# Gates stage of a graph network: variance constant to GpSimd, odd tiles' normalisation to ScalarE, first transpose moved behind the last attention product

**Trace summary.** How to read it: one execution, slowest core, us unless ns; L and a number is a source line. 1 busy time by engine, 2 the same in 40 slices (tenths; PEclk the granted TensorE clock), 3 DMA queues, 4 the chain that set the end, 5 groups by cost and what they waited for, 6 DMA issues and landing times. The chain is left out here.

```text
span 1044.9 us, 15795 instructions
## 1 busy us (share of the span) xinstructions
PE 981.1 (94%) x5652; PEld 795.2 (76%) x5652; DVE 601.5 (58%) x1272; ACT 312.8 (30%) x892; POOL 61.9 (6%) x114
## 2 busy tenths in 40 slices
PE   7999998999999999986699985999999999999997
PEld 4777676999999999984466653666997557878785
DVE  8887897999999999996222225552111112332331
ACT  2444344366565566422011111221111112210100
POOL 2000000000000000111122210000000000000000
PEclk9999998999999999989799996999999999999999
DMA  6000011011111111017572237115100005000002
GB/s 157 2 1 1 6 50 26 25 38 37 36 48 48 49 36 36 14 45 256 169 254 91 91 151 207 45 44 190 46 1 1 1 1 143 5 30 29 22 9 61
DMA packets 39570, 65.29 MB, mean 62 GB/s; under 512 B 21010, under 2 KB 24862, under 8 KB 39384
## 3 DMA queue, kind: packets, MB, share of 16 engines
q1 hardware_dynamic: 36873, 54.13, 16.7%
q0 software_dynamic: 2080, 10.23, 3.0%
q10 hardware_dynamic: 559, 0.16, 0.1%
HBM read 47.74 MB, written 16.76 MB: 62 GB/s over the span
## 5 line engine op out<-in xcount | busy, mean ns | idle before, releaser
L989 PE MATMUL O<-X,masks 125*125 125x264 f32 x1200 | 282.1, 335 | 2.9 <-DVE masks L1209 2.9
L986 PE MATMUL O<-X,CSR 125*125 125x132 f32 x1080 | 246.6, 228 | 0.0
L989 PEld LDWEIGHTS O<-X,masks 125*125 125x125 f32 x1200 | 224.0, 189 | 3.1 <-issue 3.1
L1209 DVE SCALAR_TENSOR_TENSOR masks<-a2b,NA,CSR 125x375 fp32r<-125x375 f32 (+1 forms) x360 | 212.3, 645 | 9.4 <-PE O L989 6.7
L986 PEld LDWEIGHTS O<-X,CSR 125*125 125x125 f32 x1080 | 207.5, 192 | 0.0
L1929 DVE SCALAR_TENSOR_TENSOR UL<-pw,dinv,UH 125x768 fp32r<-125x768 f32 x20 | 20.4, 1018 | 110.1 <-ACT UH L1852 110.1
L1709 PE MATMUL pw<-W 128*125 128x384 f32 x240 | 80.7, 494 | 1.0 <-ACT W L1845 1.0
L432 PE MATMUL pc<-ohs_a,ohd 125*125 125x512 f16 x375 | 77.8, 346 | 1.7 <-DVE ohs_a L637 1.6
L1709 PE MATMUL pw<-region,xr_or_h 128*125 128x384 f32 x240 | 77.6, 486 | 0.0
L1709 PEld LDWEIGHTS pw<-region,xr_or_h 128*125 128x125 f32 x240 | 45.1, 188 | 32.1
L1709 PEld LDWEIGHTS pw<-W 128*125 128x125 f32 x240 | 45.0, 191 | 31.8 <-issue 2.8
(11 more groups left out here) (244 smaller groups left out, 1403.6 us busy)
## 6 DMA issues: line engine op xcount, KB each, us to landing
a2b<-a_rows SPq DMA_DIRECT2D x12, 610.4 KB
W<-in_L_ffn_W SPq DMA_DIRECT2D x4, 1152.0 KB, 6.5
WM<-in_L_ffn_W SPq DMA_DIRECT2D x4, 1152.0 KB, 9.3
xr_or_h<-in_x SPq DMA_DIRECT2D x10, 336.0 KB
XH<-in_x SPq DMA_DIRECT2D x12, 280.0 KB
z_rows<-region SPq DMA_DIRECT2D x10, 336.0 KB
region<-y_rows SPq DMA_DIRECT2D x10, 336.0 KB
x_rows<-xr_or_h SPq DMA_DIRECT2D x10, 336.0 KB
```

The source lines that it names most:

```text
L986: nc.tensor.matmul(O[0:P, bank, d - d0, 2 * DP:4 * DP], CSR[:, s, d * P:(d + 1) * P], X[:, buf, s, 4:6, :].rearrange("p k d -> p (k d)"), ...
L989: ins = nc.tensor.matmul(O[0:P, bank, d - d0, 0:4 * DP], kept, X[:, buf, s, 0:4, :].rearrange("p k d -> p (k d)"), start=s == 0, stop=s == ...
L1209: nc.vector.scalar_tensor_tensor(masks[:, s, 0:(d1 - d0) * P], a2b[:, buf, d0 * P:d1 * P], NA1[:, s, bass.ds(h, 1)], CSR[:, s, d0 * P:d1 * ...
```

**Starting point.**

- median of 3 runs: 1049.97 us (1049.43 to 1051.14)
- the profiled execution's own time: 1046.74 us
- its span: 1044.9 us
- PE / PEld busy: 981.1 us (94%) / 795.2 us (76%)
- DVE / ACT / POOL busy: 601.5 us (58%) / 312.8 us (30%) / 61.9 us (6%)

**Reference program.**

```python
x = x + _L0_gnn_ref(_layernorm(x), src, dst, W, attn_l, attn_r, W_res)
z = _layernorm(x)                     # (x - mean) / sqrt(var + 1e-5)
gate_logits = z @ Wg + bg             # 768 -> 4
top = argmax(gate_logits)             # picks the expert of each node
y = gelu(z @ W1[top] + b1[top]) @ W2[top] + b2[top]
x = x + y
...
```

**Change tried.** GpSimd now adds the constant itself, right after VectorE's aggregate, and then takes the power. For odd tiles it also forms the negated mean and multiplies it with the result, and ScalarE normalises the tile as `scale * x + bias`; VectorE normalises even tiles only. TensorE finishes the last attention group without a break and transposes tile 0 behind it. In the last part of the kernel the reloaded rows are waited for tile by tile, not by pairs.

```diff
@@ GpSimd
+                def inverse_deviation_of(pool, t):
+                    answered[0] += 1
+                    pool.wait_ge(s_rq, answered[0])
+                    x, one = rstd[:, t:t + 1], s_pool
+                    nc.gpsimd.tensor_scalar(x, mv[:, t:t + 1, 1], EPS, None, ALU.add).then_inc(one, 1)
+                    if t % 2:
+                        nc.gpsimd.tensor_scalar(low_mean[:, t // 2:t // 2 + 1], mv[:, t:t + 1, 0], -1.0, None,
+                                                ALU.mult).then_inc(one, 1)
+                    pool.wait_ge(one, t + 1 + 2 * (t // 2) + t % 2)
+                    ins = nc.gpsimd.tensor_tensor(x, x, minus_half[:, 0:1], ALU.pow)
+                    if t % 2:
+                        ins.then_inc(one, 1)
+                        pool.wait_ge(one, t + 2 * (t // 2) + 3)
+                        ins = nc.gpsimd.tensor_tensor(shift[:, t // 2:t // 2 + 1], low_mean[:, t // 2:t // 2 + 1], x, ALU.mult)
+                    ins.then_inc(s_ra, 1)
...
                 for t in range(NT):
-                    answer_inverse_sqrt(pool, rstd[:, t:t + 1])
+                    inverse_deviation_of(pool, t)
@@ TensorE
-                    pe.wait_ge(s_z3, t + 1)
+                    pe.wait_ge(s_z3[t % 2], t // 2 + 1)
...
-                                if last and g == JOBS - 1 and s == TURN_AT:
-                                    pe.wait_ge(s_ev, JOBS * h + JOBS + 1)
-                                    turn_z(0)
...
-                    head(H - 1, 1, last=True)
+                    head(H - 1, 1)
+                    pe.wait_ge(s_ev, JOBS * H + 1)
+                    turn_z(0)
                     gates_of_tiles()
@@ ScalarE
+                def z_of(t):
+                    act.wait_ge(s_ra, first_asked + t)
+                    nc.scalar.activation(ZA[:, t, :], XR[:, t, :], ACT.Identity, bias=shift[:, t // 2:t // 2 + 1],
+                                         scale=rstd[:, t:t + 1]).then_inc(s_z3[1], 1)
+
                 def gates_of_tiles():
                     for t in range(1, NT):
+                        if t % 2 == 0:
+                            z_of(t + 1)
                         copy_zt(t)
                         copy_gates(t - 1)
                     copy_gates(NT - 1)
...
                     head(H - 1, 1, last=True)
+                    z_of(1)
                     copy_zt(0)
                     evict(H - 1, 1, 2)
                     gates_of_tiles()
@@ VectorE
-                    ch(nc.vector.bn_aggr(mv[:, t, :], stats[:, t, :]))
-                    ch(nc.vector.tensor_scalar(rstd[:, t:t + 1], mv[:, t:t + 1, 1], EPS, None, ALU.add))
-                    return ask_inverse_sqrt(dve)
+                    asked[0] += 1
+                    nc.vector.bn_aggr(mv[:, t, :], stats[:, t, :]).then_inc(s_rq, 1)
+                    return asked[0]
...
-                    dve.wait_ge(s_ra, asked_at)
-                    nc.vector.tensor_scalar(ZA[:, t, :], XR[:, t, :], mv[:, t, 0:1], rstd[:, t:t + 1],
-                                            ALU.subtract, ALU.mult).then_inc(s_z3, 1)
+                    if t % 2 == 0:
+                        dve.wait_ge(s_ra, asked_at)
+                        nc.vector.tensor_scalar(ZA[:, t, :], XR[:, t, :], mv[:, t, 0:1], rstd[:, t:t + 1],
+                                                ALU.subtract, ALU.mult).then_inc(s_z3[0], 1)
@@ last part
-                            sp.dma_start(XR[lo:hi, t, :], x2_t[lo:hi, t, :]).then_inc(s_back[t // 2], 16)
+                            sp.dma_start(XR[lo:hi, t, :], x2_t[lo:hi, t, :]).then_inc(s_rows[t], 16)
...
-                        dve.wait_ge(s_back[t // 2], 64)
+                        dve.wait_ge(s_rows[t], 96)
```

More of the change, by code:

```diff
@@ L701, in _ @@
                     nc.vector.reduce_sum(deg[:, NT - 1:NT], last_deg[:, :], AX_X)
-        JOBS, TURN_AT = len(GROUPS), 7
+        JOBS = len(GROUPS)
         quick, slow, slow_count, slow_sum = ExitStack(), ExitStack(), ExitStack(), ExitStack()
@@ L718, in program @@
         s_ev, s_evf = sem("sums_in_sbuf"), sem("sums_added")
+        s_pool = sem("deviation_steps")
         s_rec, s_nrm, s_free = sem("inverse_sums"), sem("rows_scaled"), sem("first_buffer_done")
@@ L807, in program @@
         b1r = in_side(3740, 128, NEXP * MH)
+        shift, low_mean = in_side(3868, NB), in_side(3876, NB)
         ones16 = in_side(3676, 63).bitcast(F16)[:, 0:P]
@@ L836, in program @@
         s_wg, s_b1, s_b1t, s_c3 = sem("gate_w_in"), sem("moe_b1_in"), sem("moe_b1_turned"), sem("constants3")
-        s_z3, s_zt3 = sem("z3_ready"), sem("z3_transposed")
+        s_z3, s_zt3 = [sem("z3_even_ready"), sem("z3_odd_ready")], sem("z3_transposed")
         s_ztc3, s_g3 = sem("z3t_copied"), sem("gates_done")
@@ L844, in program @@
         s_gc3, s_gt3 = sem("gates_copied"), sem("gates_turned")
+        first_asked = asked[0] + 1
         with nc.Block() as block:
@@ L900, in _ @@
                 for t in range(NT):
-                    sp.wait_ge(s_z3, t + 1)
+                    sp.wait_ge(s_z3[t % 2], t // 2 + 1)
                     for lo, hi in SHARES:
@@ L970, in quickly, with head @@
                     pe.sem_inc(s_mf, NT)
-                    def head(h, buf, last=False):
+                    def head(h, buf):
                         pe.wait_ge(s_xn, h + 1)
@@ L1639, in program @@
             pw = ps(s6, "pw6", [128, 2, 2, BANK])
-            s_back = [sem(f"x2_back{b}") for b in range(NB)]
             s_gw2, s_raw, s_bp = sem("gcn_w2_in"), sem("ffn_raw_in"), sem("ffn_bias_in")
```

**Predicted.** The prediction took TensorE to bound the gates stage and its entry. Its terms, 2.7 + 0.95 - 1.7, gave about 2.0 us gained and a forecast of 1048.0 us, range 1045.4 to 1050.8 us.

**After the run.** The edit hardly moved the run time (-0.37%).

| | before | after |
|---|---|---|
| median | 1048.76 us (10 runs, 1046.29 to 1051.14) | 1045.57 us (10 runs, 1042.07 to 1046.58) |
| profiled execution's own time | 1046.74 us | 1046.32 us |
| its span | 1044.9 us | 1044.6 us |

The ratio of the times is 0.9963, with a 95% interval of 0.9949 to 0.9977: 0.37% faster, 2.4 to 5.3 us of 1049. The change helps, and by more than the forecast of 2.0 us: 3.2 us by the medians, 3.9 us by the ratio.

The account below looks back on a forecast made before the run.

Parts of the forecast that it names:

- The first gate product near 461.4 us, 2.7 us earlier: Entry of the gates stage: from tile 1's statistics at 456.5, TensorE's first gate product comes near 461.4 us, 2.7 us earlier.
- the stop that the new order takes out: Last attention group: TensorE's 3.02 us wait for normalised tile 0 goes, and the remaining products end near 457.
- VectorE relieved is worth 0.95 us: Gates stage: VectorE, relieved of about 5 us of work, no longer stops TensorE, 0.95 us gained.
- The clock falls ahead of the first gate cycle: TensorE has little to do between 457 and 460.6; first gate cycles run some 5 us at the lower level, 1.7 us lost.
- The clock fell from 1.00 to 0.50 at the stop of the kernel before: Last attention group before the change: after TensorE's 3.02 us stop the granted clock falls from 1.00 to 0.50 for 5.2 us.
- GpSimd might become the pace, 1052.5 us: Gates stage, slower case: GpSimd takes over 5 us per tile pair against TensorE's 4.74; about 1052.5 us, chance of slower 0.11.
- The tile-by-tile wait in the last part saves nothing: Last part of the kernel: waiting tile by tile saves nothing, since VectorE waits for products there.

**Why the prediction had the direction right and the gain too small.**

The main cause of the gain is one small step taken off VectorE: with only the addition of the constant moved to GpSimd, and the rest as before, the kernel ran at 0.9964 of the time before (1045.24 against 1049.27 us), the whole change at 0.9963 and, timed a second time, 0.9958. VectorE paced the gates stage (here the time from tile 0's first statistics to the start of the last gate product, 31.76 us before). A tile took it 2.19 us before and 1.72 us with the constant moved. Tile 6 is written behind the statistics of tiles 0 to 7, eight such steps at 0.47 us, 3.8 us, and its transposes came 3.78 us sooner (18.51 instead of 22.29 us after the first statistics). The same step also brought TensorE into the stage sooner: it stopped for tile 0 in the last attention group for 2.08 us instead of 3.02, its clock stayed at the full level behind that stop, and the first gate product started 3.82 us sooner (6.59 instead of 10.41 us after the first statistics). The early entry alone gave nothing: with only TensorE's order changed the first gate product came 3.47 us sooner, and tile 6 no sooner (22.27 us).

- **The first gate product near 461.4 us, 2.7 us earlier.** Right in its number by luck: 461.36 us, against 464.16 before. Two misses cancel in it. The chain through GpSimd and ScalarE ended at 460.00, 0.6 us sooner than forecast, since VectorE came to tile 1 sooner and GpSimd's four operations took 1.78 us rather than 2.2; and the lower clock already cost 0.6 us of that product's lead (tile 1's transposes 1.43 us instead of 0.83).
- **The 2.7 us were put down to the stop that the new order takes out. This step failed.** With only TensorE's order changed the first gate product came 3.47 us sooner in the stage, the last one 1.59 us later, and the time did not move (ratio 1.0003, 0.9993 to 1.0013): TensorE waited 0.92, 1.31, 2.34 and 2.00 us for VectorE instead. With only the stop put back into the changed kernel the stage was even 1.61 us shorter (27.28 against 28.89 us). A lead at the start of a stage is no gain while another engine paces it.
- **VectorE relieved is worth 0.95 us.** The wait of 0.95 us is gone, and as a wait of TensorE it was read rightly. As the worth of VectorE's relief it was far too small: it is what remained of VectorE's lateness behind TensorE's own late start, which VectorE caused too. Moved alone, the constant shortened the stage by 3.78 us, so most of what the prediction credited to the removed stop belongs here.
- **The clock falls ahead of the first gate cycle, some 5 us at the lower level, 1.7 us lost.** Right in kind, and near in price: the slow stretch lasted 3.8 us (460.00 to 463.76), and with 16 extra transposes in the pause the clock stayed at 1.00 and the time from tile 1's transposes to tile 2's fell from 3.76 to 2.14 us, 1.6 us. But 0.6 us of it lay ahead of the first gate product, whose measured lead of 2.85 us already held it, and only 1.0 us behind it. That is the mis-sized term in the sum. From the first to the second gate product it was 3.19 us instead of 2.17, 1.02 us lost, and from there to the last 18.14 instead of 19.18 us, 1.04 us gained: 2.85 + 1.04 - 1.02 makes the measured 2.87 us, where 2.7 + 0.95 - 1.7 made 1.95.
- **The clock fell from 1.00 to 0.50 at the stop of the kernel before.** The two windows given for it read 0.89, in the 3.00 us that the stop nearly fills, and 0.50 behind it. The 1.00 is that of the attention products ahead of the stop (a window of before: length, busy time by engine, granted clock, DMA share, GB/s):

```profile
450.00:454.80 4.80, 4.76 (x42) 4.56 (x40) 4.53 (x12) 1.23 (x4) 0.00 (x0) 1.00 0.01 3
```

- **GpSimd might become the pace, 1052.5 us.** It did not: its four operations for tile 1 took 1.78 us together, and all six for tiles 2 and 3 took 3.34 us (458.15 to 461.49), where the prediction's slower case had over 5 us and TensorE takes 4.74 for two tiles.
- **The tile-by-tile wait in the last part saves nothing.** The traces agree: each of the ten tiles' rows that VectorE finishes there waits for TensorE's products, 79.4 us in all before and 79.3 after, and TensorE's own wait for these rows is 1.7 us in both. This part was not run by itself.

What the other two parts of the change do in the stage: from the constant moved alone (27.98 us), ScalarE's normalising of odd tiles brings it to 27.28 us while the stop is kept, and the new order then brings it to 28.89 us, as it leaves TensorE a pause of 2.26 us behind which the clock falls. In a kernel in which VectorE normalises all tiles the order makes no difference (27.97 against 27.98 us). In the whole time these kernels are within the intervals of one another (0.9964 for the constant moved alone, 0.9951 with ScalarE's share, 0.9963 with the new order too, 0.9965 with the new order and all tiles on VectorE), so only the traces rank them, and there is one trace of each kernel, two of the changed one.

Of the 2.87 us of the stage 2.42 reach the first gather (496.98 against 499.40 us). The first store of an expert tile comes 3.09 us sooner (522.06 against 525.15): the first product of the expert stage took 6.02 us instead of 6.78 in this pair of executions. Later parts scatter: from the first transpose of the graph convolutions' part to the end it was 413.1 us in the trace before and 415.9 after, with TensorE's code there unchanged. Of these 2.8 us 1.3 lie in the first product there (6.92 instead of 5.63 us) and 1.5 behind the last one, where the output is stored (from the start of TensorE's last 24 products to the end 12.3 us before and 13.8 after; with the constant moved alone, and the last part as before, it was 13.8 too). So the measured 3.2 to 4.4 us of the medians and ratios fit the stage's 2.9 to 3.2 us within the interval, and whether a part beyond it is real stays open.

```profile
504.03 6.02 PE L1539 MATMUL ph<-W,region 128*128 x12 [1.31 <-DVE region L1606]
```

That line is of after. The line of before:

```profile
506.36 6.78 PE L1509 MATMUL ph<-W,region 128*128 x12 [1.31 <-DVE region L1576]
```

**What to carry to other kernels.**

When TensorE goes from product to product with only short waits, price the period of the engine that feeds it as well, and ask where TensorE would be if it were quicker: the visible wait of 0.95 us hid 3.8 us of VectorE's pace, as VectorE had also made TensorE enter the stage late. A one-column operation in a chain is worth the start-to-start time that it adds (0.47 us per tile here), not its own 0.15 us. Filling or avoiding a pause of TensorE can be worth more than ending the work before it early: the pause cost 1.6 us here, and the earlier end of the attention products saved nothing by itself.

**What the runs showed of the hardware.**

- Taking a 0.15 us operation away from VectorE's chain shortened the step of a tile by 0.47 us: 0.15 of the operation, 0.15 of the wait for it, the rest by the aggregate no longer being waited for and a slightly shorter normalisation (0.62 against 0.68 us). The Trainium skill, "VectorE: DVE Perf Modes", "Rules for kernel authors", says of chained operations: "Minimize op *count*, not sems". The trace agrees on the count; it does not separate the cost of a semaphore.
- GpSimd's same addition took 0.24 us when VectorE did statistics beside it and 0.55 us beside VectorE's normalisation (the constant moved alone; both lines below are one such addition). The Trainium skill, "Perfetto Trace Analysis", "Optimizing Scalar/DVE Operations", warns that the two share an SBUF read port, so that offloading between them might not help. Here it helped: the result is needed only a tile later, and with the constant moved alone VectorE waited for GpSimd once in the stage, 0.76 us ahead of the last tile.

```profile
454.26 0.24 POOL L930 TENSOR_SCALAR rstd<-mv 125x1 f32<-125x1 f32 x1 [16.50 <-DVE mv L1178]
...
455.39 0.55 POOL L930 TENSOR_SCALAR rstd<-mv 125x1 f32<-125x1 f32 x1 [0.24 <-DVE mv L1178]
```

- The length of a single wait did not decide TensorE's clock: with only TensorE's order changed it stayed at the full level after 2.34 us and fell by the end of one of 2.00 us; after 2.08 us it stayed, both with the stop put back into the changed kernel and with the constant moved alone, and after 2.26 us it fell in both traces of the changed kernel.
